# Attention and channel-mix layer on eight cores: the last span in two halves, other step orders, other latency estimates

## The diff under test

The stages O, T, F and RV of the last span are done for rows 0 to 255 and 256 to 511 apart, in the order O a, O b, T a, F a, T b, RV a, F b, RV b. In them six PSUM banks are used, four of them those of the scores; the transposed rows and their differences get places of their own in the memory of values (Vt) and keys (Kt), the last two weight halves are loaded into Kt, and the residual rows of the last span lie in xT and in the other QO. The last pair of heads gets its denominators from matmuls that already spread them over all partitions, and is normalised on VectorE straight from PSUM, 128 columns at a time. The order of stages changes in the other spans too: K of span 2 goes with the attention of span 0, and spans 3 and 7 have K in two parts and Q at the end. `merge` goes by the work that is left, and in the last span it may put attention between the two halves of a dense item. The mixing makes xk before xr. The estimates of durations in the software clock are others (a DMA issue 0.6 us where it was 0.1), and a piece that is over 4 us old is issued at once.

```diff
 DENSE = 1.75
+HALF = DENSE / 2
+AGE = 4.0
...
-        self.clock += 0.1
+        self.clock += 0.6
...
-            piece = (lane, us, max([0.0] + [t[2] for t in needs if t]), fn)
-            if first:
-                bg.insert(0, piece)
-            else:
-                bg.append(piece)
+            piece = (lane, us, max([0.0] + [t[2] for t in needs if t]), fn, first)
+            at = sum(p[4] for p in bg) if first else len(bg)
+            bg.insert(at, piece)
...
+                lane, us, at, fn, first = bg[i]
+                if first or at < until - AGE:
+                    us = 0.0
...
+        x1l = Vt[:, 0:2 * 520 * NCH].bitcast(F32)
+        tml = Kt[:, 8192:8192 + 2 * SPW * NCH].bitcast(F32)
+        banks = [DB[0][:], DB[1][:]]
+        bank_free = {}
         dn = [0]
+        def next_bank():
+            return dn[0] % len(banks)
         def dense_bank():
-            b = dn[0] % 2
+            b = next_bank()
             dn[0] += 1
-            PE.need(bank_free[b])
+            PE.need(bank_free.get(b))
...
-        order = [("Q", 0), ("K", 0), ("V", 0)]
+            if n % NSP == NSP - 1:
+                return [("K0", n), ("O", p), ("K1", n), ("T", p), ("V", n), ("F", p), ("RV", p), ("Q", n)]
+            first = [("K", n)] if g > 1 else []
+            return first + [("O", p), ("Q", n), ("T", p), ("V", n), ("F", p), ("RV", p)]
+        order = [("Q", 0), ("K", 0), ("V", 0), ("K", 2)]
         for g in range(1, G):
             order += stages(g)
             if g + 1 < G and (g + 1) % NSP == 0:
                 order.append(("V", g + 1))
-        order += [(st, G - 1) for st in ("O", "T", "F", "RV")]
+        order += [(st, G - 1) for st in ("O", "F", "RV")]
...
+        def wtile(n):
+            e = n - (len(uses) - 2)
+            return Kt[:, 4096 * e:4096 * e + 4096] if e >= 0 else ring[n % RING][:]
+        def load_last():
+            for n in (len(uses) - 2, len(uses) - 1):
+                GP.need(tok[("pair_s", G - 1, 3)])
+                tok[("w", n)] = GP.dma(wlk, GP.e.dma_start(
+                    out=wtile(n), in_=wscr[2 * WNAMES.index(uses[n][0]) + uses[n][1]]), 8.0)
         def load_weight():
             n = nxt[0]
-            if n >= len(uses):
+            if n >= len(uses) - 2:
...
+        def xtile(g, u):
+            if g < G - 1:
+                return x1[u][:]
+            return (xT_f if u < 2 else QO_f[g % 2 ^ 1])[:, D * (u % 2):D * (u % 2) + D]
         def load_x(g, u):
             s, t0 = x_rows(g, u)
-            SY.need(tok.get(("ystore", g - 1, u)))
-            tok[("x", g, u)] = SY.dma(xsl[u], SY.e.dma_start(out=x1[u][:], in_=x_h[s, t0:t0 + 128, :]),
+            if g < G - 1:
+                SY.need(tok.get(("ystore", g - 1, u)))
+            else:
+                SY.need(tok[("xtmm", g)] if u < 2 else tok[("omm", g - 1)])
+            tok[("x", g, u)] = SY.dma(xsl[u], SY.e.dma_start(out=xtile(g, u), in_=x_h[s, t0:t0 + 128, :]),
                                       6.0)
+        def xt_read(g, t):
+            tok[("xtmm", g)] = t
+            nx = g + 2 if g + 1 in XALT else g + 1
+            if g not in XALT and nx not in XALT:
+                later(GP, 0.6, lambda: load_xt(nx), t)
+            if g == G - 1:
+                for u in range(2):
+                    later(SY, 0.6, lambda u=u: load_x(g, u), t)
...
+                    if cch == NCH // 2:
+                        PE.clock += HALF
+                        yield
...
+        def part(g, u):
+            return (0, 1, 2, 3) if g < G - 1 else (0, 1) if u < 2 else (2, 3)
...
+                    later(VE, 3.0, lambda: ln_rstd(key, g, us), ta, first=g == G - 1)
...
+                if g < G - 1:
+                    PE.need(have(("Oall", g)))
+                else:
+                    PE.need(*[have(("Opair", g, tt)) for tt in range(NPAIR - 1)], tok[("Olast", u)])
+                PE.need(have(("w", wn)))
...
+                    later(VE, 0.1 + n / 750, lambda: mixk(tt), tt)
+                def mixk(tt):
+                    VE.need(tt, tok.get(("fmm", g - 1)))
+                    tok[("mixed", g, us, ch)] = VE.done(nc.vector.scalar_tensor_tensor(
+                        out=xk[:, c0:c0 + n], in0=tmp[k][:, 0:n], scalar=muks[:, ch:ch + 1],
+                        in1=x1c[k][:, 0:n], op0=ALU.mult, op1=ALU.add), 0.1 + n / 750)
+                    later(VE, 0.1 + n / 750, mixr)
+                def mixr():
+                    VE.need(tok.get(("rmm", g - 1)))
+                    tok[("xr", g, us, ch)] = tok[("mix", i)] = VE.done(nc.vector.scalar_tensor_tensor(
+                        out=xr[:, c0:c0 + n], in0=tmp[k][:, 0:n], scalar=murs[:, ch:ch + 1],
+                        in1=x1c[k][:, 0:n], op0=ALU.mult, op1=ALU.add), 0.1 + n / 750)
+                later(GP, 0.7 + n / 512, change, tc)
+                yield
             return run
-        def f_item(g, kch, wn):
+        def t_last(ch, us):
+
...
+            g = G - 1
+            n = 128 * len(us)
+            v = 128 * us[0]
+            c0 = SPW * ch + v
+            x1k = x1l[:, 520 * ch + v:520 * ch + v + n + 1]
+            tmk = tml[:, SPW * ch + v:SPW * ch + v + n]
             def run():
                 b = dense_bank()
+                if ("edge", g) not in tok:
+                    GP.need(tok[("mix", tn[0] - 1)], tok[("attn_mm", g)])
+                    tok[("edge", g)] = GP.done(nc.gpsimd.tensor_copy(
+                        out=x1l.rearrange("p (c w) -> p c w", w=520)[:, :, 0:1],
+                        in_=lastc[:].rearrange("p (c o) -> p c o", o=1)), 0.3)
+                for u in us:
+                    PE.need(have(("a", "x", g, u)))
+                    w = 128 * (u - us[0])
+                    mi = nc.tensor.transpose(out=banks[b][:, w:w + 128],
+                                             in_=xtile(g, u)[:, 128 * ch:128 * ch + 128],
+                                             identity=idf[:])
+                t = PE.done(mi, 0.11 * len(us))
+                fill(t[2])
+                bank_free[b] = tc = evict(t, x1k[:, 1:n + 1], banks[b][:, 0:n], tok[("attn_mm", g)])
+                def change():
+                    GP.need(tc, tok[("edge", g)], tok.get(("x1l", ch)))
+                    tok[("x1l", ch)] = tc
+                    tt = GP.done(nc.gpsimd.tensor_tensor(
+                        out=tmk, in0=x1k[:, 1:n + 1], in1=x1k[:, 0:n], op=ALU.subtract), 0.1 + n / 512)
+                    later(VE, 0.1 + n / 750, lambda: mixk(tt), tt, first=True)
+                def mixk(tt):
+                    VE.need(tt, tok.get(("fmm", g - 1)))
+                    tok[("mixed", g, us, ch)] = VE.done(nc.vector.scalar_tensor_tensor(
+                        out=xk[:, c0:c0 + n], in0=tmk, scalar=muks[:, ch:ch + 1],
+                        in1=x1k[:, 0:n], op0=ALU.mult, op1=ALU.add), 0.1 + n / 750)
+                    later(VE, 0.1 + n / 750, mixr, first=True)
+                def mixr():
+                    VE.need(tok.get(("rmm", g - 1)))
+                    tok[("xr", g, us, ch)] = VE.done(nc.vector.scalar_tensor_tensor(
+                        out=xr[:, c0:c0 + n], in0=tmk, scalar=murs[:, ch:ch + 1],
+                        in1=x1k[:, 0:n], op0=ALU.mult, op1=ALU.add), 0.1 + n / 750)
+                later(GP, 0.1 + n / 512, change, tc, first=True)
+                yield
+            return run
...
+                if (g, t) == (G - 1, NPAIR - 1):
+                    for r in range(0, 128, 32):
+                        h0 = 512 * (r // 64)
+                        mi = nc.tensor.matmul(out=DEN[r:r + 32, q0:SPW], lhsT=ones[:],
+                                              rhs=P[:, p0 + h0:p0 + h0 + SPW - q0],
+                                              start=first, stop=last)
+                    PE.clock += (SPW - q0) / 2400
+                    continue
...
+                if (g, t) == (G - 1, NPAIR - 1):
+                    last_pair(g, t, tm)
+                else:
+                    epilogue(g, t, tm)
+        def last_pair(g, t, tm):
+            VE.need(tm, have(("O", pn[0] - NB)))
+            b = pn[0] % NB
+            for u in range(4):
+                c = slice(128 * u, 128 * u + 128)
+                tr = VE.done(nc.vector.reciprocal(out=rb[b][:, c], in_=DEN[:, c]), 0.92)
+                VE.need(tr)
+                tok[("Olast", u)] = VE.done(nc.vector.tensor_tensor(
+                    out=QO[g % 2][:, SPW * t + 128 * u:SPW * t + 128 * u + 128],
+                    in0=PVb[:, c], in1=rb[b][:, c], op=ALU.mult), 0.3)
         def epilogue(g, t, tm):
...
+        def last_items():
+            g = G - 1
+            for i in range(4):
+                banks.append(S[i // 2][:, 512 * (i % 2):512 * (i % 2) + 512])
+                bank_free[2 + i] = tok[("exp", bn[0] - 2 + i // 2)]
+            dn[0] = 0
+            wo, wf, wrv = [[take_weight() for _ in HALVES[st]] for st in ("O", "F", "RV")]
+            a, b = part(g, 0), part(g, 2)
+            def o(us):
```

(52 more changed lines are left out.)

## What the kernel has to compute

```python
# per sequence: x is 2048 x 1024, 16 heads of 64
attn = softmax(q @ k.T / 8 + causal_mask) @ v        # q, k, v = x @ Wq.T, x @ Wk.T, x @ Wv.T
x = layernorm(x + attn @ Wo.T)
x_prev = shift x by one row (first row zero)
xr = mu_r * x + (1 - mu_r) * x_prev
xk = mu_k * x + (1 - mu_k) * x_prev
k_act = square(relu(xk @ W_k.T))
x = layernorm(x + sigmoid(xr @ W_r.T) * (k_act @ W_v.T))
```

## Where the time went without the edit

| | us |
|---|---|
| time, median of 3 runs | 1448.03 (1447.35 to 1449.12) |
| time of the profiled execution | 1451.58 |
| its span on the slowest core (core 6) | 1450.3 |
| spans of the other cores | 1430.5 to 1446.0 |
| PE (matmul) busy | 1263.7, 87% |
| ACT busy | 724.6, 50% |
| DVE busy | 630.3, 43% |
| POOL busy | 316.8, 22% |

### Its profile

The page is one execution under the profiler, slowest core; times in us unless marked ns, Lnnn a source line. Parts: engine busy times, 40 slices in busy tenths (PEclk is TensorE's granted clock), DMA queues, the critical chain, the costliest instruction groups (busy, mean ns, idle before and its releaser), DMA issues.

```text
span 1450.3 us, 27472 instructions; the slowest of 8 cores (1430.5 to 1450.3 us)
## 1 busy us (share of the span) xinstructions
PE 1263.7 (87%) x9984; PEld 520.1 (36%) x9984; DVE 630.3 (43%) x1076; ACT 724.6 (50%) x990; POOL 316.8 (22%) x440
## 2 busy tenths in 40 slices
PE   4996986999999898999987999799989986995666
PEld 1442432333333333333433434343333333332322
DVE  0024543346425644341562655255453565243525
ACT  1344463355656576665342246345665667466021
POOL 0002133211341014111125113311142114310240
PEclk9997998999999999999989999899999999999678
DMA  9975356564242530355431473237222450134102
GB/s 159 228 184 147 116 151 160 132 219 155 98 127 74 189 125 16 124 144 191 134 123 66 182 229 114 72 129 245 100 73 99 128 190 16 66 98 165 58 23 94
DMA packets 52931, 186.45 MB, mean 129 GB/s; under 512 B 11712, under 2 KB 28224, under 8 KB 36416
## 3 DMA queue, kind: packets, MB, share of 16 engines
q0 software_dynamic: 16416, 119.54, 28.5%
q1 hardware_dynamic: 36384, 65.16, 14.0%
HBM read 159.49 MB, written 31.46 MB: 132 GB/s over the span
## 4 chain that ended last, share of the span: by engine, by line
PE 64%; DVE 8%; DMA 7%; SPq 6%; issue 5%; POOL 4%; ACT 4%; DVEq 0%; POOLq 0%; ACTq 0%
PE DB L302 13%; PE DB L474 8%; PE DB L528 8%; PE DB L403 7%; PE DB L507 7%; PE S L580 7%; PE PVb L619 6%; SPq L666 6%; DMA rb<-rec 4%; PE DB L327 4%; ACT P L593 3%; PE DEN L634 3%; DVE rec L658 3%; POOL tmp L446 2%; DMA x<-x 1%
## 5 line engine op out<-in xcount | busy, mean ns | idle before, releaser
L593 ACT ACTIVATE P<-S 128x1024 bf16<-128x1024 f32 (+3 forms) x640 | 534.6, 899 | 164.4 <-PE S L580 164.3
L580 PE MATMUL S<-QO,Kt 64*128 64x512 bf16 (+3 forms) x1280 | 188.1, 356 | 35.1 <-ACT P L593 34.5
L674 POOL TENSOR_TENSOR QO<-u_s,rb 128x512 bf16<-128x512 f32 x64 | 82.9, 1295 | 584.2 <-DMA rb<-rec 484.2
L619 PE MATMUL PVb<-P,Vt 128*32 128x512 bf16 (+3 forms) x2560 | 181.7, 362 | 29.2 <-DVE P L603 15.8
L302 PE MATMUL DB<-xT,ring 128*128 128x512 bf16 x768 | 180.1, 384 | 20.6 <-DMA ring<-wq 20.3
L603 DVE TENSOR_TENSOR P<-P,tri_s 128x512 bf16<-128x512 bf16 x128 | 61.7, 488 | 221.7 <-ACT P L593 221.5
L474 PE MATMUL DB<-xk,ring 128*128 128x512 bf16 x512 | 126.4, 410 | 29.1 <-DVE xk L460 17.1
L634 PE MATMUL DEN<-P,ones 128*32 128x256 bf16 (+1 forms) x2304 | 125.6, 273 | 14.2 <-DVE rec L658 12.0
L403 PE MATMUL DB<-ring,QO 128*128 128x512 bf16 x512 | 118.5, 385 | 16.5 <-POOL QO L674 12.9
L535 DVE SCALAR_TENSOR_TENSOR rbuf<-rbuf,DB 128x512 f32<-128x512 f32 x64 | 43.5, 679 | 188.6 <-PE DB L528 188.6
L528 PE MATMUL DB<-ring,kact 128*128 128x512 bf16 x512 | 121.3, 380 | 2.7 <-POOL kact L486 1.9
(11 more groups left out here) (52 smaller groups left out, 1093.0 us busy)
## 6 DMA issues: line engine op xcount, KB each, us to landing
ring<-wscr POOLq DMA_DIRECT2D x92, 1024.0 KB, 5.9
x<-x SPq DMA_DIRECT2D x32, 512.0 KB, 7.3
rb<-rec SPq DMA_DIRECT2D x512, 32.0 KB, 2.2
y<-x SPq DMA_DIRECT2D x32, 512.0 KB, 5.1
wscr<-ring SPq DMA_DIRECT2D x14, 1024.0 KB, 7.9
xT<-xt POOLq DMA_DIRECT2D x6, 1024.0 KB, 10.9
ring<-wq POOLq DMA_DIRECT2D x2, 1024.0 KB, 25.0
kact<-xt POOLq DMA_DIRECT2D x2, 1024.0 KB, 19.9
```

What stands on the lines that cost most here:

```text
L580: mi = nc.tensor.matmul(out=sp[:, 512 * hh:512 * hh + n], lhsT=Kt[r, T * t + 128 * j:T * t + 128 * j + 128], rhs=QO[g % 2][r, SPW * t + q0 ...
L593: tok[("exp", k)] = SE.done(nc.scalar.activation(out=p3[:, :, 0:n], in_=s3, func=AF.Exp, bias=EXP_BIAS, scale=0.125), 0.14 + 2 * n / 1145)
L619: nc.tensor.matmul(out=PVb[r:r + 32, q0:SPW], lhsT=Vt[:, D * j + 128 * t + r:D * j + 128 * t + r + 32], rhs=P[:, p0 + h0:p0 + h0 + SPW - q ...
```

## A guess before measuring

The prediction took the tail after the last attention matmul as one serial chain of 117 us, falling to about 82; 35 less, minus 4, plus 8 in front gives 39: 1409 us, range 1390 to 1427.

## Measured

Change in run time: -5.0%.

The changed kernel takes 1376.49 us (median of 4 runs) where the kernel before takes 1447.69: ratio 0.950, 95% interval 0.948 to 0.952, so about 72 us or 5.0% faster. That is outside the forecast range of 1390 to 1427, on the fast side, and nearly twice the gain that was forecast.

A forecast was written before the change was run, and what follows sets the result against it.

The forecast's parts named there:

- The step that failed: Spans before the tail: new orders, half items and load spread by what is left win 5 to 10 us, counted 8.
- the key projections' wait of 17.1 us for the mixing: In front of the tail: named among the many waits in which TensorE stands idle for some 115 us.
- The tail: After the last attention matmul: serial chain of 117 us falls to about 82, 35 less, with 4 taken off: 31.
- The terms of the forecast: Tail: last pair 1.3, projection a 7, normalisation and mixing 13, then keys, transposes, receptance and value, end; sum about 82 us.
- the wait of the output projection for the last pair: Start of the tail: one reciprocal and one product per 128 columns, about 1.3 us where 10.3 stood.
- the terms from the first keys on: Tail: keys a 7, transposes b and waits 5, receptance/value a 14, keys b 7, receptance/value b 14, end 12 to 13 us.
- The 4 us taken off for half-width matmuls and half speed: Tail: half-width matmuls run no better than their weight loads, and half speed follows idle time; 4 us off the gain.
- The other side: New orders put weight or input loads on the path, spans lose 5 us or more each, tail's 31 given back: 1455; slower 0.03.

## Afterwards

### Why the prediction was wrong

The forecast was 1409 us, a gain of 39: 31 in the tail (what follows the last exponential) and 8 in front of it. Measured were 1376.5 us and a gain of about 72. By the traces, 25 us of it came in the tail and 48 in front.

**The main cause of the outcome is one estimate, the cost of issuing a DMA in the software clock that orders the instructions.** With that number alone put back from 0.6 to 0.1 us, the changed kernel took 1417.5 us, 42 slower; put alone into the kernel before, it made that kernel about 36 us faster (1412.3 and 1413.3 against 1448.9). All old estimates together, with the rule for old pieces, cost the changed kernel 58 us (1432.9). The mechanism is a product that stood too early in GpSimd's queue: each of the eight issues that spread the reciprocals of a pair takes about 0.6 us and was counted as 0.1, so the products waited for the DMAs (460 us in all before, 297 after, mean of the cores) and held up what stood behind them in that queue, the mixing of rows and the squaring of the keys. In the kernel before, one such wait of 16.0 us held up the squarings, ACT could not empty PE's banks for 10.2 us, and PE stopped for 8.3 us in the key projection; with the number changed the product comes after the squarings, and that wait is gone. In the changed kernel with the old number a wait of 10.7 us held up the mixing, PE stood for 8.7 us in the transposes, and its clock fell to 0.59 in the next window; at the same place in the changed kernel it was busy and at 1.00. In the kernel before, the number alone took 22 us of idle time from PE in front, in the transposes, the key and the output projection, and none in the attention. Of the whole gain in front a third, 16 us, is shorter busy time of PE, from that clock (1189 to 1173 us, mean of the cores); two thirds, 32 us, are idle time gone (133 to 101 us).

**The step that failed** was the one that counted 8 us for the front ("new orders, half items and a load spread by what is left may win 5 to 10 there") and put the changed estimates at nothing, without a reason. For what it named, the 8 us were about right: with the issue cost put back, all the rest of the change wins 6.5 us in front (1321.6 to 1315.1), and that kernel's 1417.5 us lie inside the forecast range. With the issue cost right, the rest wins 11.6 (1285.1 to 1273.5). Of the named parts, the early K of span 2 and the new merge rule were undone one at a time, and the kernel took 3 and 2 us more, which is within the scatter: the early K fills span 0 and leaves span 1 without filler, and what span 7 gains by the merge rule (5.2) the tail nearly loses (4.1). The estimates change no instruction, but two rows of the traces of the kernel before pointed to them: GpSimd waited 484 us for the DMAs of its products (core 6), and an issue took 0.59 us in the chain where the number in the diff was 0.1. The prediction drew nothing from either for the front. TensorE's idle time in front, which it gave as some 115 us, was 137 on core 6, 20 of it at the start. And what it did quote, the key projections' wait of 17.1 us for the mixing, was no sign of it: 9.6 of that lay in the tail, and the wait is much the same after the change, 7.9 us in front and 7.4 in the tail on core 4.

**The tail** was right in kind and too large: 31 us forecast, 25.2 in the traces; with the old tail put back the kernel was 20 us slower. The terms of the forecast sum to 80 or 81 us and were called 82; core 4 took 91.4. The wait of the output projection for the last pair fell from 10.6 us to 2.0, nearly as forecast, and the terms from the first keys on came out within 2 us each. What was mis-sized is the stretch from the start of the projection to the keys of rows 0 to 255 (half a): 20 us were forecast, and core 4 has 31 (1284.2 to 1314.8). The normalisation of half a shares DVE with the additions and statistics of the other half and with rest work of span 6, so PE waits 5.3 us; then thirteen small steps of span 6's second normalisation, 5.6 us in all, stand in front of the mixing of half a, and PE waits 7.4 us. The prediction's sum has no term for what span 6 leaves over. How much these steps alone cost was not measured; with the old merge rule, where they came earlier, the mixing started 2.3 us sooner and the tail was 4.1 us shorter. The 4 us taken off for half-width matmuls and half speed were right as to the clock (0.68 in one window) and not needed for the matmuls: keys of the second half took 7.0 us for 64 matmuls, 0.109 us each, half of a full one. A last piece was missed: with the new tail, span 7 itself takes 6.2 us longer (167.8 against 161.6 with the old tail put back); why was not looked into.

**The other side**, that new orders would cost every span, was not idle talk: with the old estimates and all else new, spans 2, 3 and 7 took 178.4, 214.5 and 178.9 us against 172.1, 208.7 and 175.4 before. The right estimates turned that round in spans 2 and 7 (170.1 and 167.8); span 3 still takes 1.9 us longer than before.

**What stays open:** how the 16 us between one estimate put back (42) and all of them (58) are shared among the small vector steps, the GpSimd durations and the rule for old pieces; none of these was undone by itself. The issue cost holds for every DMA, also for the weight loads in GpSimd's own queue (0.57 us each there, as a mean of 92), and no run changed it for one kind alone; the traces show the path through the spread DMAs, not that it is the only one. Nor were the K in two parts with Q at the end of spans 3 and 7, or the order of the two mixings, undone. The parts do not add up either (20, 3, 2 and 58 make 83, not 72): each was undone beside the others as changed.

### What to carry to other kernels

Where a program orders in-order queues ahead of time, its estimates are part of the kernel: compare each with the trace, the cost of issuing a DMA first, before orders or merge rules are tuned. Read the waits of a lightly loaded engine too, and ask what stands behind the waiting instruction in its queue and who needs that. Before a wait is taken as a sign, divide it among the stages: one total hid a part in the tail and a part in front. And moving filler into an idle stretch gains only if it isn't missed where it came from.

### What the runs showed of the hardware

- A DMA issue on the SP queue occupied that queue for 0.59 us in the median (0.51 to 2.0; 512 issues of 32 KB before the change), and eight in a row took 5.5 to 6.1 us: they do not overlap. These DMAs landed 2.2 us after their issue in the median and up to 12.9 us, and the product waits for the last of eight. The Trainium skill, "DMA: Bandwidth & Descriptors", section "Anatomy of one DMA", gives about 2.0 us fixed for a DMA issued from GpSimd; the median here is near that, though it is of DMAs from SP, and the 12.9 us are not in that figure. The same section says that a semaphore wait happens on the issuing sequencer before dispatch; the trace agrees: SP's queue waited 616 us for reciprocals on core 6 before the change.
- PE's clock followed its waits: after 8.66 us of idle time it was 0.59 in the window that follows, so of its two levels mostly the lower, 1.2 GHz. A wait in mid-kernel can so cost more than its own length.
- Small DVE steps took three times as long while GpSimd worked: the steps of the second normalisation (128x4, f32) took 0.15 to 0.17 us each before 1305.1 us and after 1309.7, and 0.46 to 0.50 us each in between, while GpSimd ran its eight subtractions (1305.08 to 1309.65, core 4 after the change). Over the whole run the median of such a step was 0.16 us.
- The same work issued in another order, with nothing else changed but the engine of a few copies, differed by 36 us, 2.5%.
